# ScalarE builds one of the two low one-hots of each sort-table column; 464 table columns by products instead of 448

**Profile.** The page is one execution under the profiler, slowest core; times in us unless marked ns, Lnnn a source line. Parts: engine busy times, 40 slices in busy tenths (PEclk is TensorE's granted clock), DMA queues, the critical chain, the costliest instruction groups (busy, mean ns, idle before and its releaser), DMA issues.

```text
span 4275.2 us, 95608 instructions
## 1 busy us (share of the span) xinstructions
PE 3246.4 (76%) x12066; PEld 1875.8 (44%) x12067; DVE 2418.5 (57%) x5888; ACT 447.9 (10%) x664; POOL 2876.5 (67%) x2978
## 2 busy tenths in 40 slices
PE   5799987777777778777777777777777777777994
PEld 3653333333333345333333334433333333456993
DVE  9279985444444455445444445444554454567666
ACT  0620000000000002000000001100000000122552
POOL 0777877777777764777777775577777777305662
PEclk8899998888878888878888888888888888888997
DMA  2100013333333333333333333333333333421226
GB/s 92 44 18 0 0 35 106 106 105 106 105 106 105 106 90 111 106 105 105 105 106 105 106 105 94 108 105 106 105 106 105 106 105 106 138 86 39 90 92 216
DMA packets 204604, 404.24 MB, mean 95 GB/s; under 512 B 57904, under 2 KB 122160, under 8 KB 204400
## 3 DMA queue, kind: packets, MB, share of 16 engines
q0 software_dynamic: 133344, 335.11, 27.3%
q1 hardware_dynamic: 64672, 60.88, 4.4%
q10 hardware_dynamic: 6384, 6.42, 0.4%
HBM read 355.91 MB, written 46.32 MB: 94 GB/s over the span
## 4 chain that ended last, share of the span: by engine, by line
DMA 47%; PE 13%; POOL 13%; issue 13%; ACTq 8%; DVE 4%; SPq 1%; POOLq 0%; DVEq 0%; ACT 0%
DMA gath<-g_rows,tables 45%; POOL records L609 9%; ACTq L811 7%; PE bank L1206 4%; POOL gath L622 4%; PE bank L973 2%; PE bank L1217 2%; PE bank L1090 1%; DVE selfp L1303 1%; DMA hT_all<-expert_rows 1%; ACTq L813 1%; PE bank L961 1%; PE bank L1137 1%; PE bank L1194 1%; PE bank L1179 0%
## 5 line engine op out<-in xcount | busy, mean ns | idle before, releaser
L622 POOL DMA_INDIRECT gath<-g_rows,tables x2346 | 2218.5, 946 | 718.4 <-ACTq L814 650.9
L1090 PE MATMUL bank<-gath,onehot 128*128 x4998 | 1994.2, 503 | 794.1 <-SPq L477 482.6
L1090 PEld LDWEIGHTS bank<-gath,onehot 128*128 128x128 f32 x4998 | 943.2, 227 | 1821.1 <-issue 1790.0
L1487 DVE TENSOR_TENSOR acc<-acc,bank 128x257 f32 x2499 | 1053.8, 422 | 968.3 <-PE bank L1090 737.9
L1468 DVE TENSOR_TENSOR onehot<-bank,tables 128x1152 f32<-128x1152 f32 (+1 forms) x294 | 379.6, 1291 | 522.7 <-PE bank L1090 410.9
L609 POOL DMA_INDIRECT records<-selfp x336 | 388.3, 1156 | 202.1 <-issue 105.9
L801 ACT COPY misc<-hT_all 128x256 f32<-128x256 f32 x147 | 58.6, 404 | 2834.0 <-DMA gath<-g_rows,tables 1558.5
L1017 PE MATMUL bank<-selfp 128*128 128x512 f16 (+1 forms) x1792 | 348.5, 333 | 2.8 <-DVE selfp L1378 2.8
L1376 DVE TENSOR_SCALAR selfp<-gath,selfp,tables 128x128 f16<-128x128 f16 x896 | 245.2, 325 | 2.1 <-PE bank L1017 1.9
L1017 PEld LDWEIGHTS bank<-selfp 128*128 128x128 f16 x1792 | 142.0, 98 | 209.0 <-DVE selfp L1378 141.1
L1098 PE MATMUL bank<-ws,misc 128*128 (+1 forms) x588 | 211.8, 498 | 0.0
(11 more groups left out here) (264 smaller groups left out, 1472.9 us busy)
## 6 DMA issues: line engine op xcount, KB each, us to landing
gath<-g_rows,tables POOLq DMA_INDIRECT x2346
g_rows<-gath SPq DMA_DIRECT2D x21, 896.0 KB, 4.1
hT_all<-expert_rows SPq DMA_DIRECT2D x14, 896.0 KB, 12.1
acc<-in_x SPq DMA_DIRECT2D x7, 896.0 KB, 11.1
misc<-in_x SPq DMA_DIRECT2D x7, 896.0 KB, 5.1
features<-gath SPq DMA_DIRECT2D x7, 896.0 KB, 4.1
out_rows<-selfp ACTq DMA_DIRECT2D x7, 896.0 KB, 9.3
records<-selfp POOLq DMA_INDIRECT x336
```

The lines of the kernel that those rows point to most:

```text
L622: pool.indirect_dma_start(gath3[:, j % RING, 0:C], None, g_dram, bass.IndirectOffsetOnAxis(ap=slot_src[:, j:j + 1], axis=0))\
L1090: pe.matmul(banks[bank_of(b)][:, 0:AW], onehot3[:, b], gath[:, bass.ds(place, AW)], start=True, stop=True).then_inc(summed, 1)
L1487: nc.vector.tensor_tensor(acc[:, row], acc[:, row], banks[bank_of(b)][:, 0:AW], ALU.add)\
```

**Old kernel.**

| | before |
|---|---|
| measured, median of 3 | 4275.3 us |
| the profiled execution, its time / its span | 4276.98 / 4275.2 us |
| busy over the span: PE, PEld, DVE, ACT, POOL | 76%, 44%, 57%, 10%, 67% |
| granted TensorE clock over the span, share of full | 0.859 |
| granted TensorE clock in 300 to 550 us | 1.00 |
| in 400 to 450 us busy: PE, DVE, ACT, POOL | 50.00, 50.00, 0.00, 39.19 us |
| products of the table columns (L1017) | 1792 matmuls, 348.5 us |
| scatters of the table columns (POOL L609) | 336, 388.3 us busy, 202.1 us idle before them |
| chain that ended last, by engine | DMA 47%, PE 13%, POOL 13%, issue 13%, ACTq 8%, DVE 4% |

**Reference program.**

```python
h = layernorm(x) @ W_in + b_in
deg = maximum(segment_sum(ones, dst, n), 1.0)[:, None]
for l in range(3):
    agg = segment_sum(h[src], dst, n) / deg
    h = relu(agg @ W_agg[l] + h @ W_self[l] + b_hid[l])
x = x + (h @ W_out + b_out)
x = x + moe_ffn(layernorm(x))      # router, 6 experts, top 2
```

**Modification.**

`PE_COLS` goes from 448 to 464, so 16 columns move from GpSimd's scatters to TensorE's products. For every product column ScalarE makes the low one-hot that is scaled by `part_b`, in two activations: the distance `|lane - pos_lo|` of 128 elements, then `relu(part_b - part_b * distance)`, which is `part_b` where the distance is 0 and 0 elsewhere. The distances go through a ring of 4, and VectorE keeps the other low one-hot and the high one. VectorE negates `part_b` once (`minus_b`). TensorE waits for both engines for each column. ScalarE's clearing of `acc` now stands behind its loop over the columns, and so do its copies behind that.

```diff
@@ -42,7 +42,7 @@
 IW = TURNS + 1
 CUT = 512
 
-PE_COLS = 448
+PE_COLS = 464
 SC_COLS = COLS - PE_COLS
 assert PE_COLS % PERM == 0 and SC_COLS % 2 == 0
 assert NT == BODIES * BODY == STEPS and SLOTS == GSTEPS * RING and COLS % PERM == 0
@@ -209,6 +209,8 @@
         CHUNKS = [(a, min(a + P, SLOTS)) for a in range(0, SLOTS, P)]
         local_t, tile_t = (selfp[:, r * (7 * P // 2):(r + 1) * (7 * P // 2)].bitcast(F16)
                            for r in range(2))
+        minus_b = dec_c[:, 0:PE_COLS]
+        low_gap = [dec_c[:, PE_COLS + r * (P // 2):PE_COLS + (r + 1) * (P // 2)].bitcast(F16) for r in range(4)]
         dec_d = dec_a
         dec_bi, dec_ci, scattered_recs = (v.bitcast(I32) for v in (dec_b, dec_c, dec_e))
         dec_ei = scattered_recs
@@ -313,6 +315,8 @@
         scattered = [sem(f"scattered{h}") for h in range(2)]
         table_in = sem("table_in")
         p_used = sem("p_used")
+        gap_ready = sem("gap_ready")
+        low_b_ready = sem("low_b_ready")
         turns_counted = sem("turns_counted")
         turns_summed = sem("turns_summed")
         past_ready = sem("past_ready")
@@ -774,6 +778,25 @@
                 evac_g(i)
             input_layer(BODIES - 1)
             evac_g(BODIES - 1)
+
+            act.wait_ge(p_ready, 1)
+
+            def low_gap_of(b, at):
+                act.activation(low_gap[b % 4], iota_h[:, 0:P], ACT.Abs, bias=pos_lo[:, at], scale=-1.0)\
+                    .then_inc(gap_ready, 1)
+
+            act.sem_inc(low_b_ready, 4)
+            low_gap_of(0, bass.ds(0, 1))
+            with act.Fori(0, PE_COLS // PERM) as i:
+                for b in range(PERM):
+                    at = bass.ds(i * PERM + b, 1)
+                    act.wait_ge(low_b_ready, i * PERM + (b + 2))
+                    low_gap_of(b + 1, bass.ds(i * PERM + (b + 1), 1))
+                    act.wait_ge(gap_ready, i * PERM + (b + 1))
+                    act.wait_ge(p_used, i * PERM + (b + 1))
+                    act.activation(p_lo[:, b, 1], low_gap[b % 4], ACT.Relu, bias=part_b[:, at],
+                                   scale=minus_b[:, at]).then_inc(low_b_ready, 1)
+
             act.copy(acc[:, :], zeros[:, 0:1].to_broadcast([P, NT * AW])).then_inc(acc_zeroed, BODIES)
 
 
@@ -1012,6 +1035,7 @@
                 with pe.Fori(first, last) as i:
                     for b in range(PERM):
                         pe.wait_ge(p_ready, i * PERM + (b + 2))
+                        pe.wait_ge(low_b_ready, i * PERM + (b + 5))
                         for part in range(2):
                             for k, (a, z) in enumerate(SPLIT):
                                 ins = pe.matmul(banks[2 * part + k][:, 0:z - a], p_lo[:, b, part],
@@ -1332,6 +1356,7 @@
 
 
 
+            link(nc.vector.tensor_scalar(minus_b, part_b[:, 0:PE_COLS], -1.0, None, ALU.mult))
             tail = slice(PE_COLS, COLS)
             link(nc.vector.tensor_scalar(sc_rec, part_a[:, tail], 1024.0, None, ALU.mult))
             link(nc.vector.tensor_tensor(sc_rec, sc_rec, part_b[:, tail], ALU.add))
@@ -1372,9 +1397,8 @@
 
                         dve.wait_ge(p_used, i * PERM + (b + 1))
                         at = bass.ds(i * PERM + b, 1)
-                        for part, value in enumerate((part_a, part_b)):
-                            nc.vector.tensor_scalar(p_lo[:, b, part], iota_h[:, 0:P], pos_lo[:, at],
-                                                    value[:, at], ALU.is_equal, ALU.mult)
+                        nc.vector.tensor_scalar(p_lo[:, b, 0], iota_h[:, 0:P], pos_lo[:, at],
+                                                part_a[:, at], ALU.is_equal, ALU.mult)
                         nc.vector.tensor_scalar(p_hi[:, b], iota_h[:, 0:PW], pos_hi[:, at], None,
                                                 ALU.is_equal).then_inc(p_ready, 1)
 
```

**After the run.** The edit saved 1.0% of the run time.

| | before | after |
|---|---|---|
| measured, median | 4276.67 us (4 runs) | 4231.96 us (4 runs) |
| ratio, 95% interval | | 0.9895 [0.9877, 0.9912] |
| span of the profiled execution | 4275.2 us | 4231.6 us |
| granted TensorE clock over the span | 0.859 | 0.857 |
| product columns / scatters | 448 / 336 | 464 / 320 |

The account below looks back on a forecast made before the run. The prediction took ScalarE, at about 0.72 us a column, to become the bound: 464 x 0.72 = 334 us, some 15 us less; with 1 us charged for later key tables, 14 us less, 4261 us, range 4249 to 4300.

Parts of the forecast that it names:

- VectorE set the pace of the products: Table columns: TensorE's loads wait 0.33 us for VectorE's last one-hot, work 0.44 us; 448 x 0.78 = 349 us.
- the rest of VectorE's work could go at 0.61 us a column: Table columns: VectorE loses one of two low one-hots, the pair costing 0.33 of 0.78 us, so 0.61 us.
- that is the most it can give: GpSimd's scatters before the join: moving 16 away frees 16 x 1.57 = 25 us, the most the change can give.
- a race in balance: End of the table columns: scatters at 1.57 us each end within a few microseconds of the products.
- ScalarE's column: Table columns: ScalarE becomes slowest, activations of 0.31 and an estimated 0.40 us, together about 0.72 us a column.
- its waits and addresses were hidden: ScalarE's column loop: the waits are hidden within its about 0.72 us a column.
- the way to the slower side: ScalarE's three waits and register addresses don't hide: 0.82 us a column, 31 us more, kernel about 4306 us; slower has 0.24.
- The forecast had 15: Table columns: 464 x 0.72 = 334 us against 349 us now, some 15 us less.
- the clearing costs almost nothing behind the columns: Accumulator clearing, 10.7 us, falls beside the join and decoding; 1 us charged for later key tables.

**Why the prediction was wrong.**

**The main cause of the 44.7 us.** VectorE made three one-hots for each column of the sorted table, at 0.78 us a column, and TensorE's products waited for it. With one of them made by ScalarE the slowest engine needs 0.677 us a column, and the scatters that GpSimd issues for the rest of the table, the other half of the race, went from 1.55 to 1.32 us each. That moves the last product from 595.4 to 553.4 us of the span, and the first gather, from which the rest follows unchanged, from 606.8 to 564.3. With the third instruction put back on VectorE as mere extra work, the kernel took 4288.1 us beside 4281.7 for the kernel before: the whole gain gone. The scatters had to get faster as well: at their old pace the last of 320 started at 567.6 us (the old kernel with only the 16 columns moved), which by itself would have held the gain near 27 us (594.5 less 567.6).

**Right: VectorE set the pace of the products.** The prediction read it from the 0.33 us for which TensorE's weight loads waited for VectorE in every column. Adding 16 product columns to the old kernel, without the split, made it 10.4 us slower (4292.1 beside 4281.7), near the 16 x 0.78 = 12.5 us that this pace asks for. That the rest of VectorE's work could go at 0.61 us a column isn't shown: at 0.66 it was busy 98% of the time.

**The step that failed: "that is the most it can give".** The prediction took the two ways of filling the table as a race in balance, gave the scatters 16 x 1.57 = 25 us, and put that as a cap on the gain. The lower end of its range, 26 us below the time before, matches this cap. It treated 1.57 us a scatter as a property of GpSimd. It was not: the same scatters go at 1.32 us in the kernel after, so their last one starts 76 us sooner, not 25, and they set nothing any more. The old profile held the hint. These are windows of GpSimd's scatters in the kernel before (stretch, length, busy us (count), granted clock, DMA share, GB/s):

```profile
140.00:220.00 80.00, 60.63 (x64) 1.00 0.19 58
300.00:460.00 160.00, 127.82 (x103) 1.00 0.02 0
```

Ahead of the columns, where VectorE was idle, a scatter took 80 / 64 = 1.25 us, beside VectorE's one-hots 160 / 103 = 1.55, although the DMA queues were then far less busy (0.02 against 0.19). A work item that takes longer beside another engine's loop is not a fixed price when that loop changes. With the third VectorE instruction back the scatters took 1.55 us again; with the same instruction reading PSUM in place of SBUF they took 1.37, although VectorE needed 0.91 us a column for its three instead of 0.78. So what holds up GpSimd goes with VectorE's SBUF-to-SBUF instructions. The Trainium skill has a mechanism for it under "SBUF — State Buffer", section "Who interferes with whom": a VectorE tensor_scalar between SBUF operands can take the port pair that it shares with GpSimd, and the other one then waits. The trace agrees in direction and source; that the loser is fully blocked for the whole instruction can't be read here, since a scatter grew only by about a quarter (1.25 to 1.55 us), and in the run with the PSUM source about half of them took 0.96 us, as long as beside an idle VectorE. How much of the step from 1.55 to 1.32 us is the missing instruction and how much the shorter column, in which it falls otherwise, stays open.

**The term that was mis-sized: ScalarE's column.** 0.72 us was estimated, from 0.31 for the activation with a bias and 0.40 for the one with bias and scale (0.71, rounded up), the second scaled from a row of 256 elements. Measured, the starts lie 0.29 and 0.38 us apart, 0.677 together; 464 x 0.043 = 20 us. ScalarE ran from 238.1 to 552.6 us with one gap of 0.5 us, so its waits and addresses were hidden as forecast, and the way to the slower side (0.82 us a column) didn't come about. The Trainium skill has the price under "ScalarE: Activation LUTs", section "What ACT_TABLE_LOAD costs": 186 ns and 0.833 ns an element, 93 ns for each per-partition operand, and 93 ns of overlap back to back. For 128 elements that is an estimated 0.29 and 0.39 us, 0.68 a column; the trace agrees with 0.677.

**Left out: 7 us of the stage besides the columns' pace.** The prediction compared 448 x 0.78 = 349 us with 464 x 0.72. The products before ran from 242.6 to 595.4 us, 352.8 us, 3.4 more than the columns' pace asks for; VectorE also builds small tables between the first columns, and TensorE's loads wait up to 2.9 us for it there. Now TensorE waits for VectorE once, for 0.5 us: 240.6 to 553.4 us is 312.8, a little under 464 x 0.677 = 314, as ScalarE starts some columns ahead. So the 42.0 us are 349.4 - 314.1 = 35.3 by the pace, about 4.7 by the rest of the stage, and 2.0 by its earlier start, which may be chance (a second execution of the new kernel has its first product at 241.3 us, the old kernel with 464 columns at 241.4). The forecast had 15, nothing and nothing.

**Right: the clearing costs almost nothing behind the columns.** One microsecond was charged. From the first gather to the first sum it is 15.9 us instead of 14.5, but a second execution of the same kernel has 13.5, and with the clearing ahead of the columns it is 15.8, so no price of the clearing can be read there. With the clearing put back ahead of the columns the kernel took 4243.3 us against 4230.2 with it behind, 13.1 us slower, more than the 10.7 us of the clearing itself.

**The 16 moved columns were no part of the gain.** With the split between ScalarE and VectorE alone and 448 columns the kernel took 4231.6 us beside 4281.7; the ratio to the kernel before was 0.9879 [0.9863, 0.9896], against 0.9895 [0.9877, 0.9912] with 464; the first gather started at 554.1 us instead of 564.3. Since the scatters had become faster too, there was nothing left for the move to balance: with 448 columns the last of 336 scatters started at 540.7 us, still ahead of the last product at 543.2.

**What to carry to other kernels.**

When two engines race to one join, ask for each pace in the profile what it depends on before using it as a cap: compare it with the same work in a stretch where the other engine is quiet. Relieving the slowest engine can speed up a third one that it had held up, and then a re-balancing made by the old paces goes the wrong way. Work that must be done anyway, as a clearing, belongs behind the loop of the engine that sets the end, where other engines' work hides it.

**What the runs showed of the hardware beyond what was expected.**

- An indirect DMA of 128 rows on GpSimd went at 1.25 us with VectorE idle, at 1.55 us beside three 16-bit SBUF-to-SBUF instructions in each 0.78 us, at 1.32 us beside two in each 0.67 us, and at 1.37 us beside two from SBUF and one from PSUM in each 0.91 us (there 0.96 or 1.17 us each, and 0.30 us between two).
- Two dependent activations of 128 elements, with one and with two per-partition operands, went at 0.677 us a pair on ScalarE, with three waits in each round and 0.5 us of idle time in 464 rounds.
- Four fp16 products of 512, 270, 512 and 270 columns with a weight load each went at 0.666 us in the kernel after, at the full granted clock of 1.00 (2.4 GHz) and with no wait named for the loads: there TensorE is as slow as ScalarE, so by these paces a faster ScalarE alone would gain little more.
